# Hyperbolic edge stage of a graph network: coefficients for sixteen tiles at once, weighted one-hots, the receiving node's factor at the nodes

### What does this kernel compute?

```
mobius_add(-x, y):
    num = (1 - 2 x.y + |y|^2) * (-x) + (1 - |x|^2) * y
    den =  1 - 2 x.y + |x|^2 |y|^2
    sub = num / max(den, 1e-15)
logmap(y, x):  max(1 - |x|^2, 1e-15) * artanh(|sub|) * sub / |sub|
agg[receiver] += w * logmap(y, x)
```

### What was edited?

Coefficients are computed for 16 tiles at once (W = 16, 26 steps, written out without a loop). One coefficient per edge is left (cw, 38 instructions in place of 41 and a copy): ScalarE multiplies the one-hot of each tile by it while it widens it, in place of scaling the rows, and the column beside the gathered rows carries the other factor. The factor 1 - |x|^2 goes to the nodes, in the stage behind. X is copied out by ScalarE. The table of nodes has 257 columns (264 before), the layer norm ahead no longer transposes its output, whose place the one-hots take, and the order of work on all engines is rewritten.

```
 def coefficients(c, dve, b, X, Y, V, w, own_share, ask):
-    c.step(stt(A, V, -2.0, Y, ALU.mult, ALU.add))
+    c.step(stt(A, V, 2.0, Y, ALU.mult, ALU.subtract))
...
-    c.step(ts(A, A, 1.0, None, ALU.add))
+    c.step(ts(own_share, A, -1.0, None, ALU.add))
...
     c.link(tt(cw, cw, r1, ALU.mult))
-    c.step(stt(A, A, -1.0, cw, ALU.mult, ALU.mult))
-    c.link(tt(B, B, cw, ALU.mult))
-    return A, B
...
+    W = 2 * G
+    NS = NT // W
+    RING = 3
...
-                rows = mb("rows", [128, U, G, XG])
-                onehot_b, onehot = mb("onehot_b", [128, 2, G, P], BF16), mb("onehot", [128, U, G, P])
-                onehot_t = mb("onehot_t", [P, 2, G, 128])
+                rows = mb("rows", [128, RING, W, D + 1])
+                onehot_b = mb("onehot_b", [128, RING, W, P], BF16)
+                room = S.xT[:].rearrange("p k n -> p (k n)")
+                weight_of = room[:, 0:W * P].rearrange("p (t e) -> p t e", e=P)
+                onehot_t = room[0:P, W * P:W * (P + 128)].rearrange("p (t e) -> p t e", e=128)
...
+                    def select(k):
...
+                        dve.tensor_tensor(onehot_b[:, k % RING], bc_mid(S.iota[:, 0:P], W),
+                                          bc(local[:, k * W:(k + 1) * W], P), ALU.is_equal).then_inc(selected, 1)
...
+                    def dot(k, t):
+                        n = k * W + t
+                        dve.wait_ge(own_in, n + 1)
+                        if n >= 2:
+                            dve.wait_ge(dotted, n - 1)
+                        dve.tensor_tensor_reduce(junk[:, t % 2, :], bank_of(t)[:, 0:D], rows[:, k % RING, t, 0:D],
+                                                 1.0, 0.0, ALU.mult, ALU.add, V[:, k % 2, t:t + 1]).then_inc(dotted, 1)
...
                     def coefs(k):
+                        h = k % 2
+                        sums = [lambda t=t, b=b: add(k - 1, t, b) for t, b in enumerate(blocks_of(dve, k - 1))] \
+                            if k >= 1 else [None] * W
+                        dots = [lambda t=t: dot(k + 1, t) for t in range(W)] if k + 1 < NS else []
+                        gaps = iter([work for pair in itertools.zip_longest(sums, dots) for work in pair])
...
+                        c = Chain(dve, coef_step, k * COEF)
+                        c.meanwhile = fill
...
+                    select(0)
+                    columns(0)
+                    for t in range(W):
+                        dot(0, t)
+                    for k in range(NS):
+                        if k + 1 < NS:
+                            select(k + 1)
+                        coefs(k)
...
                 @block.scalar
                 def _(act):
...
-                            act.activation(v, v, ACT.Copy, scale=cols[:, h, 3, t:t + 1]).then_inc(scaled, 1)
+                    def own(k, t):
+                        n = k * W + t
+                        act.wait_ge(looked_up, n + 1)
+                        act.copy(X[:, k % 2, t:t + 1], bank_of(t)[:, D:D + 1]).then_inc(own_in, 1)
+                    def weigh(k, t):
...
+                        act.activation(weight_of[:, t, :], onehot_b[:, k % RING, t, :], ACT.Copy,
+                                       scale=cols[:, k % 2, 11, t:t + 1]).then_inc(weighed, 1)
...
+                    answers = {3: 0, 5: 1, 9: 2}
...
+                    for k in range(NS):
+                        if k + 1 < NS:
+                            for half in range(2):
+                                open_half(k + 1, half)
+                        for t in range(W):
+                            if k >= 1:
+                                weigh(k - 1, t)
+                            if k + 1 < NS:
+                                own(k + 1, t)
+                            if t in answers:
+                                answer(k, answers[t])
...
                 @block.tensor
                 def _(pe):
...
+                    for k in range(-1, NS + 1):
+                        new = k + 1 < NS
+                        if new:
+                            for half in range(2):
+                                turn_half(k + 1, half)
+                            blocks = blocks_of(pe, k + 1)
+                        for t in range(W):
+                            if k >= 1:
+                                total(k - 1, t)
+                            if new:
+                                look_up(k + 1, t, blocks[t])
...
+                dots(x2, S.xn, S.xn)
+                ch.link(ts(g, x2, -1.0, 1.0, ALU.mult, ALU.add))
+                scale(acc, g)
                 for t in range(NB):
                     ch.step(stt(acc[:, t, :], S.xn[:, t, :], S.acc[:, t, D:D + 1], acc[:, t, :], ALU.mult, ALU.add))
...
-        lambda: layer_norm(nc, S, "ln4"),
+        lambda: layer_norm(nc, S, "ln4", turn=False),
```

More of the change, by code:

```diff
@@ L8 @@
+import itertools
 from contextlib import ExitStack, contextmanager
@@ L1852, in _, with coefficients @@
                     ch.link(dve.scalar_tensor_tensor(S.x[:], S.acc[:, :, 0:D], 0.0, S.x[:], ALU.max, ALU.add))
-def coefficients(c, dve, b, X, Y, V, w, ask):
+def coefficients(c, dve, b, X, Y, V, w, own_share, ask):
     tt, ts, stt = dve.tensor_tensor, dve.tensor_scalar, dve.scalar_tensor_tensor
     den, rd, A, B, s2, s2m, r1, s, p, m, r2, cw, large = (b(k) for k in range(13))
-    c.step(stt(A, V, -2.0, Y, ALU.mult, ALU.add))
+    c.step(stt(A, V, 2.0, Y, ALU.mult, ALU.subtract))
     c.step(ts(B, X, -1.0, 1.0, ALU.mult, ALU.add))
     c.link(tt(den, X, Y, ALU.mult))
-    c.step(tt(s2, A, X, ALU.add))
+    c.step(tt(s2, X, A, ALU.subtract))
     c.link(stt(den, V, -2.0, den, ALU.mult, ALU.add))
@@ L1941, in hyperbolic @@
     ends, local, blk = S.end["dst"], S.local["dst"], S.blk["dst"]
-    FILL_EVERY = 2
-    COEF = 41
+    W = 2 * G
+    NS = NT // W
+    RING = 3
+    COEF = 38
     with phase(nc, "hyp") as (sb, sem):
-        dve_step, act_ask, act_done = sem("dve_step"), sem("act_ask"), sem("act_done")
+        dve_step = sem("dve_step")
         ch = Chain(None, dve_step)
         with ExitStack() as ctx:
-            nodes = ctx.enter_context(nc.sbuf_tensor("hyp_nodes", [P, NB, D + 8], F32))
+            nodes = ctx.enter_context(nc.sbuf_tensor("hyp_nodes", [P, NB, D + 1], F32))
             junk = ctx.enter_context(nc.sbuf_tensor("hyp_junk", [128, 2, D], F32))
@@ L1954, in _ @@
                     sp.wait_ge(filled, 1)
-                    sp.dma_start(S.rows.rearrange("(t p) c -> p t c", p=P), nodes[:]).then_inc(stored, 16)
+                    sp.dma_start(S.rows_c.rearrange("(t p) c -> p t c", p=P), nodes[:]).then_inc(stored, 16)
                     sp.wait_ge(stored, 16)
@@ L1961, in _ @@
                     ch.step(dve.memset(S.acc[:], 0.0))
-                    ch.step(dve.tensor_copy(nodes[:, :, 0:D], S.xn[:]))
-                    ch.link(dve.memset(nodes[:, :, D:], 0.0))
+                    ch.link(dve.tensor_copy(nodes[:, :, 0:D], S.xn[:]))
                     for t in range(NB):
@@ L1968, in _ @@
                     dve.sem_inc(filled, 1)
[L1970 to L1974, removed]
+            gathered = [sem(f"gathered{u}") for u in range(2 * RING)]
+            (go, selected, turned, opened, looked_up, columns_in, dotted, own_in, act_ask, act_done, coef_step, ready,
+             weighed, summed, added) = (
+                sem(x) for x in ("go", "selected", "turned", "opened", "looked_up", "columns_in", "dotted", "own_in",
+                                 "act_ask", "act_done", "coef_step", "coefs_ready", "weighed", "summed", "added"))
             jobs = []
@@ new lines, in hyperbolic @@
+                onehot_b = mb("onehot_b", [128, RING, W, P], BF16)
+                room = S.xT[:].rearrange("p k n -> p (k n)")
+                weight_of = room[:, 0:W * P].rearrange("p (t e) -> p t e", e=P)
+                onehot_t = room[0:P, W * P:W * (P + 128)].rearrange("p (t e) -> p t e", e=128)
+                X, V = mb("X", [128, 2, W]), mb("V", [128, 2, W])
+                Y, wts = mb("Y", [128, 2, W]), mb("wts", [128, 2, W])
+                cols = mb("cols", [128, 2, 13, W])
+                LB = 4
@@ new lines, in bank_of, with blocks_of @@
+                def bank_of(t):
+                    return S.ps[:, 4 + t % LB, 0:D + 1]
+                def blocks_of(eng, k):
+                    _, values = nc.values_load_multi_w_load_instructions(
+                        blk[0:1, k * W:(k + 1) * W], engines=[eng.engine], min_val=0, max_val=NB - 1,
+                        skip_runtime_bounds_check_because="the sort counts the starts of blocks 1 to NB - 1 that lie at "
+                                                          "or below the tile, so the id lies in 0 to NB - 1")
+                    return values
@@ L1989, in _ @@
                 @block.gpsimd
                 def _(pool):
-                    gather_groups(pool, ends, S.rows, rows, summed, gathered, go)
+                    for n in range(GROUPS):
```

(143 more changed lines are left out.)

### What did one profiled run look like?

The page is one execution under the profiler, slowest core; times in us unless marked ns, Lnnn a source line. Parts: engine busy times, 40 slices in busy tenths (PEclk is TensorE's granted clock), DMA queues, the critical chain, the costliest instruction groups (busy, mean ns, idle before and its releaser), DMA issues. The chain is left out here.

```text
span 8990.7 us, 92616 instructions
## 1 busy us (share of the span) xinstructions
PE 5546.4 (62%) x22602; PEld 3765.3 (42%) x22603; DVE 4204.2 (47%) x11871; ACT 1840.8 (20%) x3938; POOL 3895.6 (43%) x3696
## 2 busy tenths in 40 slices
PE   3884777566466656677975555339964554454472
PEld 2553555455344444454543444225642232232461
DVE  9002777555631266644565777861133343344003
ACT  1221000111011122221113444212321221121120
POOL 5776666666646556620004444100016635660431
PEclk9997888766678878887986777658986776675786
DMA  2442110333335555520002222100013323331332
GB/s 61 115 113 62 21 20 14 86 92 88 72 103 153 116 126 159 157 71 3 11 6 73 59 57 57 25 1 15 14 35 87 89 52 89 89 79 38 105 120 72
DMA packets 429138, 630.44 MB, mean 70 GB/s; under 512 B 177054, under 2 KB 297985, under 8 KB 428868
## 3 DMA queue, kind: packets, MB, share of 16 engines
q0 software_dynamic: 189504, 352.40, 15.7%
q1 hardware_dynamic: 239364, 275.17, 10.1%
HBM read 484.74 MB, written 141.59 MB: 70 GB/s over the span
## 5 line engine op out<-in xcount | busy, mean ns | idle before, releaser
L741 POOL DMA_INDIRECT conv_rows<-rows_b,end_dst x832 | 835.5, 1004 | 1530.7 <-SPq L2415 1145.8
L773 DVE TENSOR_TENSOR acc<-acc,ps 125x256 f32 (+2 forms) x2080 | 879.6, 423 | 1134.6 <-issue 317.9
L741 POOL DMA_INDIRECT gat_rows<-rows,end_dst x832 | 869.9, 1046 | 527.5 <-issue 231.1
L2461 PE MATMUL ps<-conv_rows,conv_weight_of 128*125 128x256 f32 x1664 | 633.9, 518 | 672.1 <-issue 269.6
L741 POOL DMA_INDIRECT hyp_rows<-rows,end_dst x416 | 408.1, 981 | 1032.7 <-SPq L1976 492.6
L2461 PEld LDWEIGHTS ps<-conv_rows,conv_weight_of 128*125 128x125 f32 x1664 | 357.8, 244 | 948.3 <-issue 460.0
L1300 PE MATMUL ps<-xT,experts_w 128*128 128x500 f32 (+1 forms) x1344 | 561.1, 556 | 183.4 <-DMA experts_w<-in_L_ffn_w 159.1
L311 POOL DMA_INDIRECT records_src<-by_src_edge_stage,by_src_edge_slot x400 | 520.7, 1302 | 328.7 <-DMA by_src_edge_stage<-edge_rows 216.7
L741 POOL DMA_INDIRECT mpnn_rows<-rows_b,end_src x416 | 470.9, 1132 | 335.6 <-POOLq L1492 120.9
L880 DVE TENSOR_REDUCE gat_red<-ps 125x8 f32<-125x1024 f32 x416 | 504.0, 1217 | 227.4 <-remote 122.8
L476 POOL DMA_INDIRECT records_dst<-front_back,front_dst_addr x400 | 496.7, 1242 | 261.4 <-issue 261.4
(11 more groups left out here) (566 smaller groups left out, 10014.5 us busy)
## 6 DMA issues: line engine op xcount, KB each, us to landing
mpnn_edge<-records_src SPq DMA_DIRECT2D x104, 512.0 KB
edge_rows<-front_edge_ring SPq DMA_DIRECT2D x100, 503.9 KB
by_src_edge_stage<-edge_rows SPq DMA_DIRECT2D x100, 503.9 KB
xT<-in_L_ffn_w SPq DMA_DIRECT2D x68, 512.0 KB
gat_rows<-rows,end_dst POOLq DMA_INDIRECT x832
conv_rows<-rows_b,end_dst POOLq DMA_INDIRECT x832
front_attr<-in_edge_attr SPq DMA_DIRECT2D x100, 125.0 KB
rows_b<-acc SPq DMA_DIRECT2D x3, 3125.0 KB
```

Source lines behind the costliest of these rows:

```text
L741: pool.indirect_dma_start(out=rows[:, n % U, t, :], out_offset=None, in_=table, in_offset=bass.IndirectOffsetOnAxis(ap=ends[:, n * G + t:n ...
L773: dve.tensor_tensor(here, here, S.ps[0:P, t % banks, 0:width], ALU.add).then_inc(added, 1)
L2461: pe.matmul(S.ps[0:P, t, 0:D], weight_of[:, q.slot, t, :], rows[:, q.slot, t, :], start=True, stop=True).then_inc(summed, 1)
```

### How fast was the old version?

| what | value |
|---|---|
| median of 3 runs | 9005.1 us |
| runs | 8987.88 to 9007.68 us |
| profiled execution, its own time | 8993.06 us |
| span of its trace | 8990.7 us |
| first to last gather of the hyperbolic edges, starts | 4752.1 to 5699.2 us |
| last sum of the hyperbolic edges, start | 5750.9 us |
| VectorE busy over the whole span | 47% |
| TensorE matmul busy over the whole span | 62% |

### What happened to the run time?

Change in run time: +4.6%.

The changed kernel takes 9396.7 us (median of 8 runs, 9385.6 to 9426.0) beside 8987.9 us for the kernel before, measured with it: ratio 1.0456, 95% interval 1.0437 to 1.0474, or 409 us slower where 238 us faster had been forecast (257 by the sum in the prediction). The edge stage, from the first gather to the last sum, grew from 998.8 to 1404.3 us in the traces. That is 405.5 us: but for 3 us, all of the loss is there.

The account below looks back on a forecast made before the run. VectorE's chain was taken to bound the edge stage: 26 steps of 27 us plus some 35 us make 737 us, 262 less; with node costs, net about 257 less. Forecast 8750 us, between 8650 and 8870.

Parts of the forecast that it names:

- the sum in the prediction: Whole kernel: 262 us less in the edge stage, about 9 more for node scaling, perhaps 4 back: net about 257 less.
- 27 had been forecast: Edge stage: a step of 16 tiles takes 27 us, so 26 steps take 702 us.
- VectorE's chain: Edge stage: VectorE's small instructions, with dots and adds between, set the pace; VectorE busy 176 of 250 us before.
- 7 us of small instructions: VectorE, edge stage: 7 us a group of dependent and cheap instructions, now paid once per 16 tiles: minus 7.
- 2.6 us of copies: VectorE, edge stage: sixteen copies of X at 0.16 us leave it, minus 2.6 us a step.
- The 3 us for a new serial start of each step: Edge stage, each step: 3 us added for one-hots, transposes, two openings and a first weighing before the first add.
- 416 at about 1.25 us: GpSimd, edge stage: 416 gathers take at most some 520 us with their gaps, below the stage.
- The rival: Edge stage: TensorE stays at its low clock, 2.56 us a tile, 1064 us for 416, kernel about 9075 us; slower: chance 0.03.
- the 262 of the forecast sum: Edge stage: 702 us of steps plus some 35 for filling and draining make 737 us, 262 less than about 999.
- The 2.4 us a group: Edge stage before: 19.2 us per group against 16.8 inside a loop turn; the rest, 2.4, is what loop ends cost.

### Why was the prediction wrong?

**The main cause.** The change tied ScalarE and TensorE into a loop that goes round once a tile. On TensorE it puts the sum of a tile ahead of the look-up for the next step; on ScalarE it puts the copy of X, which waits for that look-up, ahead of the weighing of the next tile, for which the next sum waits. Each engine works its queue in order, so weighing, sum, look-up and copy follow one another: 2.62 us a tile, of which TensorE idles 0.55. A step of 16 tiles takes 53.6 us where 27 had been forecast, and the stage 1404.3 us in place of the 998.8 before. With the look-up and the sum swapped on TensorE and nothing else, the kernel took 9000.5 us in place of 9396.7, which is 396 of the 409 us lost. With the copy of X back on VectorE in place of the swap, it took 8952.9 us. Two cuts at different places of the same loop remove the loss; the loop is the cause. The Trainium skill, "PSUM — Partial Sum Buffer", section "Engine vs sequencer instructions", says that the queues of ScalarE, VectorE and GpSimd are strict first-in first-out and that TensorE's products start in program order; this trace agrees (a weighing starts 0.05 us after the copy ahead of it started, and the copy had waited 2.17 us).

**About half of its price came by way of the clock.** With its short idle time in every turn, TensorE was granted 0.50 (1.2 GHz) for a millisecond on end, where in the kernel before it had 0.70. With one unread product put into each idle time, order and waits unchanged, the clock was 0.74 and the stage 191 us shorter (1404.3 to 1213.7); the swap, at 0.73, made it 396 us shorter. The remaining 205 us, at a like clock, are what the turns themselves cost. In the run with the unread products a regular turn took 2.63 us where the clock was at its lower level and 1.69 us where it was at the higher one, so the loop costs time at either level: without it, with the swap and the later wait for rows, sums started 1.71 us apart at the lower level and 0.87 us apart at the higher one. The shares are not exact: they rest on one execution with the unread products, in which the clock went up and down. The Trainium skill, "TensorE: Matmul & The Clock Gate", section "What's actually happening", says that the gate goes by how busy TensorE has been recently; this case agrees, since more work on it, 416 products, raised the mean clock of the stage from 0.51 to 0.74.

**The step that failed: that VectorE's chain sets the pace of the stage, while ScalarE and GpSimd stay below it.** The prediction took what VectorE would no longer do off the time of two groups, and let the other engines run beside it. VectorE's own work did shrink about as forecast: 7 us of small instructions and 2.6 us of copies were to go from each step, 250 us in 26 steps, and its busy time in the stage fell by 198, from 694.7 to 496.5 us; ScalarE's fell from 436.7 to 323.8. But the prediction took the overlap of the engines for granted and did not follow one tile through the waits of ScalarE and TensorE: what set the pace was their loop, at 2.62 us a tile. The order of calls in the diff is enough to see the loop: list for each queue what stands directly ahead of each wait, and see whether the list comes back to itself within one tile.

**The 3 us for a new serial start of each step were too few.** One reason was not looked at. Of the gathers only the rate was bounded (416 at about 1.25 us, below the stage). When one may start was not asked: rows go into a ring of three steps, the second half of a step's gathers may start only when the last sum of three steps earlier is done, and VectorE asks for all 16 tiles at the start of a step. In the step that was read, the first of these eight gathers starts at 5474.75 us and VectorE has its rows at 5488.46. It waits 10.3 us there, 264 us in all. Yet taking that wait away alone, with each half of the rows waited for only ahead of the dot that reads it, gave back only 67 us (9329.8 us), since the loop of ScalarE and TensorE had been working behind it; taken away together with the loop, it gave 144 us more than the swap (8856.7 us against 9000.5).

**The rival was the nearer one.** The slower case had TensorE at its low clock at 2.56 us a tile and 9075 us, at a chance of 0.03. Pace and clock came out like that (2.62 us, 0.50), but the agreement in pace is partly luck: the rival filled the 2.56 us with TensorE's work alone, and TensorE worked for 2.07 us of each turn and idled for 0.55. Its reason was missing: it took the clock for something that might happen, not for what a loop with regular idle times brings about, and it left out the waits at the start of a step.

**The mechanism that was hoped for exists.** Without the loop and the wait for rows the kernel took 8856.7 us, 1.5% faster than before (ratio 0.9851, 0.9834 to 0.9867), with a stage of 878.2 us in place of 998.8. That is 121 us, not the 262 of the forecast sum: a step takes 32.1 us and not 27, which makes 26 x 5.1 = 133 of the 141 us between them. VectorE waits 4.6 us for the first sum of a step, so the serial start (7.1 us from the start of the one-hots to the first add) was sized too small here too, and 4.8 us for a late sum. What delays the late sum was not tested.

**One reading was off without harm.** The 2.4 us a group that were put down to the ends of the loop hold the start of the stage as well: the first sum came 54.6 us after the first gather, about 1 us for each of the 52 groups. The forecast started from the time inside a loop turn and did not use the 2.4.

### What carries over to other kernels?

When work is moved to another engine's queue, follow one tile through the waits of all engines: if the list of "stands behind" and "waits for" closes within one tile, the engines in it take turns, and the length of the turn sets the pace, however little each has to do. Changing the order of two calls in one queue can be enough to open it: here, the look-up that another engine waits for went ahead of the sum that waits for that engine. A wait that is long in the profile need not be worth its length: 264 us of waiting for rows were worth 67 us while a slower loop ran behind them, and 144 us without it.

### What did the runs show of the hardware that was not expected?

Idle times of 0.55 us in turns of 2.62 us, with TensorE busy 65% of the time, went with a granted clock of 0.50 throughout. In the kernel before, busy 59% of the time, it was 0.70; there TensorE worked 9.0 us on end in the loop turn that was read, with pauses of 3.4 and 7.7 us. The two shares do not compare directly, since the same product takes longer at the lower clock (median 636 ns for a sum, 382 before).

Adding 416 products of no use to the changed kernel made it 215 us faster, in one execution.

In three steps of the changed kernel read one after the other, the gather that began 0.1 us after VectorE's one-hots (2.24 us) took 2.96 us, where the median gather takes 0.95. It is one of the eight that VectorE then waits for. Whether the one-hots delay it was not tested.
